# Seven scale products of the feed-forward's last two quarters go from VectorE to POOL

**Profiler page.** One profiled execution on the slowest core, in us unless ns is written; L12 is line 12 of the kernel. 1 busy time (PEld: TensorE's weight loads), 2 busy tenths in 40 slices (PEclk: granted clock), 3 DMA queues, 4 the chain that ended last, 5 costly groups with the idle time before them and its releaser, 6 DMA issues.

```text
span 2529.3 us, 38996 instructions
## 1 busy us (share of the span) xinstructions
PE 2314.0 (91%) x13952; PEld 1308.4 (52%) x13952; DVE 1548.7 (61%) x3113; ACT 1230.1 (49%) x2842; POOL 671.0 (27%) x973
## 2 busy tenths in 40 slices
PE   8889999989988999998998999999899899999776
PEld 3665544545465544554556554454555655445343
DVE  4665652469866553347977646245797755515688
ACT  5762312259675322127967431223886833122395
POOL 0003140027401223013820213202480031310366
PEclk9999999999999999999999999999999999999988
DMA  8001011010210110101030111001003010000000
GB/s 310 18 11 51 24 47 34 1 50 1 90 52 10 51 50 22 34 12 39 9 132 2 33 51 31 19 33 50 1 12 130 2 60 24 31 17 1 0 1 34
DMA packets 58996, 99.87 MB, mean 39 GB/s; under 512 B 13237, under 2 KB 13749, under 8 KB 58297
## 3 DMA queue, kind: packets, MB, share of 16 engines
q1 hardware_dynamic: 58808, 97.39, 11.7%
HBM read 88.99 MB, written 8.39 MB: 39 GB/s over the span
## 4 chain that ended last, share of the span: by engine, by line
PE 64%; ACT 17%; DVE 14%; issue 4%; POOL 0%; DMA 0%; ACTq 0%; POOLq 0%; DVEq 0%; SPq 0%
PE psum L418 23%; PE psum L412 14%; ACT prob L836 7%; PE psum L444 4%; PE psum L504 3%; DVE neg_max L1123 3%; ACT f_z L1023 2%; PE psum L472 2%; ACT f_a L1021 2%; DVE bn L1071 2%; PE psum L817 2%; PE psum L570 2%; DVE f_a L1130 1%; DVE f_top L1412 1%; PE psum L590 1%
## 5 line engine op out<-in xcount | busy, mean ns | idle before, releaser
L418 PE MATMUL psum<-weights,mixed 128*128 128x512 f32 x768 | 341.7, 595 | 0.0
L412 PE MATMUL psum<-xT,weights 128*128 128x512 f32 x768 | 338.7, 595 | 2.4 <-ACT xT L872 2.4
L836 ACT ACTIVATE prob<-psum,neg_max 128x128 f32<-128x128 f32 (+3 forms) x512 | 264.5, 543 | 110.0 <-DVE neg_max L1123 110.0
L1450 POOL TENSOR_SCALAR var<-stats 128x1 f32<-128x1 f32 x192 | 64.1, 334 | 949.9 <-DVE stats L1072 949.9
L1123 DVE TENSOR_REDUCE neg_max<-psum 128x1 f32<-128x128 f32 (+3 forms) x512 | 217.1, 481 | 80.8 <-PE psum L509 46.1
L872 ACT COPY xT<-psum 128x512 f32<-128x512 f32 x128 | 70.9, 587 | 363.6 <-PE psum L472 363.6
L1463 POOL TENSOR_TENSOR f_a<-f_a,f_z 128x256 f32<-128x256 f32 x256 | 204.9, 811 | 114.2 <-DVE f_a L1130 111.3
L418 PE MATMUL psum<-weights,xT 128*128 128x512 f32 x512 | 232.3, 598 | 0.0
L412 PEld LDWEIGHTS psum<-xT,weights 128*128 128x128 f32 x768 | 142.9, 190 | 172.3 <-issue 170.8
L418 PEld LDWEIGHTS psum<-weights,mixed 128*128 128x128 f32 x768 | 141.7, 190 | 170.6 <-issue 169.8
L1102 DVE TENSOR_TENSOR x<-psum,x 128x512 f32<-128x512 f32 x128 | 88.3, 690 | 230.7 <-PE psum L418 177.8
(11 more groups left out here) (240 smaller groups left out, 4073.1 us busy)
## 6 DMA issues: line engine op xcount, KB each, us to landing
xT<-in_xT SPq DMA_DIRECT2D x8, 1024.0 KB, 6.3
x<-in_x SPq DMA_DIRECT2D x8, 1024.0 KB, 8.8
out<-x SPq DMA_DIRECT2D x16, 512.0 KB, 2.8
weights<-in_a_k SPq DMA_DIRECT2D x4, 1024.0 KB, 5.4
weights<-in_a_q SPq DMA_DIRECT2D x4, 1024.0 KB, 5.2
weights<-in_a_v SPq DMA_DIRECT2D x4, 1024.0 KB, 5.2
w1f<-in_w SPq DMA_DIRECT2D x4, 1024.0 KB, 15.1
w2f<-in_w SPq DMA_DIRECT2D x4, 1024.0 KB, 17.4
```

The costliest lines, as they stand in the source:

```text
L412: last = mm(bank[:, 0:n], weights[weight][:, c, heads(g)], rhs(c), start=(c == 0), stop=(c == C - 1))
L418: last = mm(bank, lhsT(c), weights[weight][:, c, :], start=(c == 0), stop=(stop and c == C - 1))
L836: last = run(sb["prob"][:, slot, o:o + keys], bank[:, o:o + keys], ACT.Exp, bias=sb["neg_max"][:, n, qc, j:j + 1], accum_out=sb["a_sum"][: ...
```

**Timings so far.**

| what | value |
| --- | --- |
| median of 3 runs | 2537.33 us (2534.89 to 2537.69) |
| the profiled execution's own time | 2531.09 us |
| its span | 2529.3 us |
| mean granted TensorE clock | 0.989 of full speed |
| PE busy | 2314.0 us (91%) |
| DVE busy | 1548.7 us (61%) |
| ACT busy | 1230.1 us (49%) |
| POOL busy | 671.0 us (27%) |
| scale products (L398) on POOL | 84 of 128x512, median 1269 ns |
| scale products (L398) on DVE | 44 of 128x512, median 684 ns |

**Computes.**

```python
def act_quant(x):
    scale = 127.0 / jnp.clip(jnp.max(jnp.abs(x), axis=-1, keepdims=True), 1e-05)
    return jnp.clip(jnp.round(x * scale), -128, 127) / scale

h = bit_linear(x, w1)                     # 512 -> 2048
h = depthwise_conv1d(h.transpose(0, 2, 1), conv_w, conv_b).transpose(0, 2, 1)   # 3 taps
h = jax.nn.silu(h)
return bit_linear(h, w2)                  # 2048 -> 512, act_quant(h) inside
# outside: x = _layernorm(x + _L1_ffn_ref(...))
```

**Patch.** VectorE keeps the first four products of the last quarter. POOL takes the three of the third quarter (i = 5, 6, 7) and the last four of the last quarter (i = 4 to 7) that VectorE had. The totals of the two counters that ScalarE waits for follow; the order of the steps stays as it is.

```diff
-       "f_silu_done": 32, "f_scaled": 21, "f_scaled_dve": 11, ...
+       "f_silu_done": 32, "f_scaled": 28, "f_scaled_dve": 4, ...
...
 def scaled_by_dve(s, i):
 
-    return s == NSUB - 1 or (s == NSUB - 2 and i >= 5)
+    return s == NSUB - 1 and i < M // 4
```

More of the change, by code:

```diff
@@ L56 @@
        "f_pad": 4, "e_shift_ready": 8, "f_tmp_ready": 8, "f_xq_ready": 8, "f_diag_ready": 16, "f_unit_ready": 2, "f_tap_done": 128, "f_tap2_done": 64, "f_conv_done": 64,
-       "f_silu_done": 32, "f_scaled": 21, "f_scaled_dve": 11, "f_hq_ready": 16, "f_out_filled": 8, "f_out_taken": 8,
+       "f_silu_done": 32, "f_scaled": 28, "f_scaled_dve": 4, "f_hq_ready": 16, "f_out_filled": 8, "f_out_taken": 8,
        "bias_added": 24, "ctx_loaded": 48,
```

**Estimate beforehand.** At each sequence's end nothing overlaps enough to hide the scale products in the chain product, rounding, TensorE, addition. Three sequences at 4.0 us and one at 4.8 make about 17, taken as 15: 2537.3 + 15 = 2552 us, range 2544 to 2559.

**After the run.** Change in run time: +0.57%.

| | before | after |
| --- | --- | --- |
| median | 2536.11 us (4 runs, 2530.85 to 2537.69) | 2550.48 us (4 runs, 2549.25 to 2550.57) |
| ratio | | 1.0057, 95% interval 1.0041 to 1.0073: slower |
| the profiled execution's own time, and its span | 2531.09 us, 2529.3 us | 2550.57 us, 2548.8 us |
| mean granted TensorE clock | 0.989 | 0.985 |
| POOL busy | 671.0 us | 704.3 us |

The time of the kernel before spreads over 7 us from run to run, with no change in it, and its profiled execution was a quick one. So the medians differ by 14.4 us and the two profiles by 19.5 us; against 19 more runs of the kernel before, with a median of 2533.32 us, the changed kernel is 17.2 us slower. What follows therefore rests on distances within one sequence's end, which nearly all repeat from sequence to sequence.

What follows compares the result with a forecast made beforehand.

Steps and rivals of the forecast that it cites:

- The last quarter's wait: Last quarter of each sequence: POOL's four products start behind the third quarter's rstd, so the addition comes 3.6 us later.
- The clock: Before the last 16 matmuls TensorE idles some 3.3 us, its clock falls near 1.2 GHz, costing 1.2 us per sequence.
- The third quarter: Three products on POOL end even with VectorE's; earlier rounding gives back up to 0.8 us in the first three sequences.
- The last sequence's third quarter: Last sequence's end: the earlier rounding gives back nothing, since the chain there runs through TensorE's queue.
- The sum: All four ends: three sequences at 3.6 - 0.8 + 1.2 = 4.0 us, the last at 4.8, together about 17 us.
- The deduction from 17 to 15 us: After each end: the next sequence's first steps may absorb some loss, so 15 us is taken instead of 17.
- The way to the other side: VectorE hands over sooner, next attention hides late rounding in three ends: about 2539 us, or 2535 if the last hides too.

**Why the prediction was right in its total and wrong in one step.**

**The main cause of the measured outcome** is that the last quarter's four products on POOL begin late and hold up everything behind them, in each of the four sequences. They stand in POOL's list behind two rstd computations that wait for VectorE's statistics; they began 4.4 us after the third quarter's first addition, where VectorE had begun them 3.2 us after it, and took 5.11 us instead of 2.46. The last quarter's addition came 12.8 us behind the third quarter's, where it had been 8.55. With the last quarter's four products alone on POOL the kernel took 2549.32 us, as with the whole change (2550.48). With the products kept on POOL, but started right behind VectorE's own four, the distance was 8.0 us and the kernel took 2532.29 us beside 2533.32 before.

- **The direction and the total: right, the closeness partly luck.** 2552 us was forecast, in 2544 to 2559; the median was 2550.48 us against 2536.11, 14.4 us more where 15 were forecast. The kernel before spreads over 7 us. Against its median in 19 other runs, 2533.32 us, the difference is 17.2 us, and two profiled executions differ by 19.5 us. The terms, too, were off in both directions: too large for the last quarter, too small for the third.
- **The last quarter's wait: right, and about the right size.** By the prediction POOL's products stand behind the rstd and put the addition off by 3.6 us at the clock of before (its own terms add up to 3.5). With TensorE's clock held up by filling matmuls, the distance was 11.83 us against 8.55: 3.3 us. Four products took 5.11 us, 0.07 more than four times 1.26.
- **The clock: right in kind, 0.2 us too large.** The prediction said that TensorE's idle stretch of about 3.3 us would bring the clock down, at 1.2 us per sequence. It stood still for 2.94 us, the granted clock went from 1.00 to 0.64 and 0.67, which is 1.2 GHz instead of 2.4 for a part of those two windows, and the last 16 matmuls took 5.31 us instead of 3.63. Twelve filling matmuls took 0.96 us per sequence out again. The two levels are those that the Trainium skill (TensorE: Matmul & The Clock Gate, Part 1: The HAM clock gate) gives for an idle and a busy array. By that, the trace agrees: a granted clock of 1.00 before the stretch, and 0.64 and 0.67, between the two levels, behind it. The fall is not certain, though. In the kernel with only the last quarter's four products on POOL, one of four sequences kept a clock of 1.00 after the same 2.94 us, and lost 1 us less.
- **The third quarter: wrong.** The step was: "That is even. The rounding of products 4 and 5 comes earlier, which I estimate to give back up to 0.8 us in each of the first three sequences, and nothing in the last". Measured was a loss of 0.65 us in each of the first three and 1.39 in the last; with the third quarter's three products alone on POOL it was 0.63 to 0.67 and 1.32. The gain is there, and a little larger: from the matmuls that spread the last quarter's scales to the third quarter's addition 3.55 us pass instead of 4.51. What failed is a term put at nothing: the prediction took VectorE's own chain as unchanged, though the trace of the kernel before has one of its operations, 0.17 us alone, at 0.99 us beside a POOL product (at 610.23 us, second quarter). That chain makes those scales, with five operations of 0.17 to 0.23 us and a pair of 0.49 us together. While POOL works through its products, two of the five take 0.92 and 1.19 us and the pair takes 1.44, and the matmuls of the scales wait for them and come 1.61 us later. 1.61 - 0.96 is the loss of 0.65 us. With POOL's three products cut to half their length the same operations took 0.39, 0.65 and 0.90 us, those matmuls came as early as before the change, and 0.95 us came back in three sequences and none in the last.
- **The last sequence's third quarter.** That the rounding gives back nothing there was right: 3.45 us pass from the scales' matmuls to the addition, before and after. But 1.39 us were lost. In the changed kernel with filled idle stretches, and in the one with POOL's last four products ahead, it was only 0.42 us, with the 12 matmuls ahead of the scales at 2.75 us as before. The other 0.97 us is TensorE's clock: in the profile of the changed kernel it came back later, and those 12 took 3.99 us. It also came back later (3.14 us for the 12, 0.54 us lost) with the third quarter left as it was, so this part is not shown to come from the change.
- **The sum** had 4.0 us for a sequence and 4.8 for the last; the profiles have 4.6 to 4.9 for the first three (0.65 + 3.96, then 0.63 + 4.24 and 0.65 + 4.24) and 5.6 for the last. The deduction from 17 to 15 us, because the next sequence might absorb some, is not borne out by the profiles: from the end of one sequence to the next one's first addition the changed kernel takes within 0.3 us as long as before, and only 0.5 of the 20.0 us are missing from the spans' difference. The way to the other side that the prediction named, with the late rounding hidden in three ends, did not happen either.

**What to carry to other kernels.**

A move to an idle engine is judged by when its list lets the work begin, and only then by how long it takes: here the same four products on the slower engine cost 4.2 us per sequence behind two waits, and nothing when placed ahead of them and started when VectorE's own four were done. Before work goes to POOL, look at what VectorE does at the same time: here short operations of a dependent chain waited until the POOL instruction under way had ended, and products started together held each other up. An estimate of the clock belongs in the sum whenever a new idle stretch of TensorE is about as long as one after which the trace before shows it reduced; and a difference of 2 to 3 us in total time says little in this kernel until the profiles have been compared at TensorE's granted clock, place by place.

**What the runs showed of the hardware.**

- VectorE's `TENSOR_SCALAR` on 128x2 elements, 0.17 to 0.23 us alone, took up to 1.19 us while POOL multiplied 128x512 elements, and ended within 0.05 us of a POOL product's end. `TENSOR_REDUCE` and `RECIPROCAL` kept their 0.17 us among the same POOL products (660.01 and 660.41 us in the changed kernel). So did the `TENSOR_SCALAR` between them, at 660.21 us, where one POOL product ended and the next began. The addition of a quarter's result to `x`, which reads one tile from PSUM and one from SBUF, kept its 0.72 to 0.75 us while POOL did its four.
- Four products of VectorE and four of POOL, started together, took 6.83 us until both were done, 5.70 us for VectorE's and 6.79 for POOL's. One engine behind the other took 2.50 + 4.94 = 7.44 us, so starting together won 0.6 us for the eight and cost VectorE's four 3.2 us.
- The Trainium skill (SBUF — State Buffer, Who interferes with whom) calls the port pair that VectorE and GpSimd share an exclusive lock for a whole instruction, held by VectorE's `tensor_scalar` where it runs in a two-port mode and by a `tensor_tensor` with both inputs in SBUF. By that rule, the trace agrees in that VectorE's `TENSOR_SCALAR` operations end with a POOL product (that they ran in a two-port mode is not shown). It differs in the total: full exclusion would give the 7.44 us, and 6.83 were measured, so something of the instructions does overlap.
- After a stretch of 2.94 us without matmuls the granted clock was reduced in seven places of eight (0.64 in the window behind the stretch in the changed kernel's last sequence) and stayed at 1.00 in one; after stretches of 0.35 and 0.55 us it was 1.00.
- The clock can come back at different times in the same work. The same matmuls in the third sequence took 4.39 us in the kernel before at a granted clock of 1.00, and 7.30 us at 0.51 with the third quarter's three products on POOL, some 480 us behind the last of those products.
